# Both tiled attention stages of layer 0 on 32x32 tiles, values two sequences wide, outputs selected by a copy and a predicated copy

**Trace summary.** How to read it: one execution, slowest core, us unless ns; L and a number is a source line. 1 busy time by engine, 2 the same in 40 slices (tenths; PEclk the granted TensorE clock), 3 DMA queues, 4 the chain that set the end, 5 groups by cost and what they waited for, 6 DMA issues and landing times.

```text
span 239.5 us, 8332 instructions
## 1 busy us (share of the span) xinstructions
PE 226.2 (94%) x3336; PEld 195.3 (82%) x3336; DVE 163.4 (68%) x494; ACT 130.6 (55%) x321; POOL 70.3 (29%) x102
## 2 busy tenths in 40 slices
PE   7899999999999999999999999999999999995784
PEld 6557989787988898888988898889888988794772
DVE  5897665587757784687558775778478746677573
ACT  2557433466735665565646773666465565664341
POOL 6400240304343164315422343316431642102100
PEclk9999679999999999999999999999999999999599
DMA  6962100230022400250024101330123002400002
GB/s 212 358 153 51 43 3 7 57 93 28 0 41 49 135 0 20 52 148 0 5 50 120 44 0 40 57 122 0 26 51 99 0 11 50 117 3 0 3 0 88
DMA packets 16030, 13.97 MB, mean 58 GB/s; under 512 B 3600, under 2 KB 15504, under 8 KB 16016
## 3 DMA queue, kind: packets, MB, share of 16 engines
q1 hardware_dynamic: 14480, 11.88, 19.5%
q10 hardware_dynamic: 1536, 1.90, 2.5%
HBM read 7.47 MB, written 2.10 MB: 40 GB/s over the span
## 4 chain that ended last, share of the span: by engine, by line
PE 79%; DVE 8%; issue 4%; ACT 2%; SPq 2%; POOL 1%; DMA 1%; POOLq 0%; DVEq 0%
PE bank L947 46%; PE bank L1049 8%; PE bank L1238 4%; PE bank L1027 4%; PE bank L1058 3%; DVE kv L636 3%; PE bank L954 2%; SPq L246 2%; PE bank L981 1%; PE bank L986 1%; PE bank L1127 1%; PE bank L1405 1%; DMA v_wide<-k_v 1%; PE bank L1103 1%; PE bank L1147 1%
## 5 line engine op out<-in xcount | busy, mean ns | idle before, releaser
L304 POOL TENSOR_TENSOR rstd<-var_eps,minus_half 128x2 f32<-128x2 f32 x16 | 11.3, 706 | 89.4 <-DVE var_eps L619 89.4
L381 ACT ACTIVATE k_v<-bank 128x512 f32<-128x512 f32 x32 | 19.0, 598 | 33.5 <-PE bank L947 30.2
L392 ACT ACTIVATE kv<-bank,head_scale 128x256 f32<-128x256 f32 x64 | 25.1, 479 | 4.9 <-PE bank L1027 4.9
L295 POOL TENSOR_TENSOR xt_lo<-xn,xn_hi 128x256 fp32r<-128x256 f32 x14 | 18.6, 1343 | 19.9 <-DVE xn_hi L628 19.9
L373 ACT ACTIVATE xn<-bank,nbias,rstd 128x256 f32<-128x256 f32 x28 | 14.3, 563 | 16.2 <-DVE nbias L624 16.0
L636 DVE TENSOR_TENSOR kv<-bank,block_mask 128x512 f32<-128x512 f32 x32 | 20.6, 684 | 2.1 <-PE bank L1027 2.0
L1049 PE MATMUL bank<-kv,q 64*32 64x128 f32 x1024 | 19.6, 282 | 1.7 <-DVE kv L636 1.1
L1027 PE MATMUL bank<-v_wide,k_v 64*32 64x128 f32 x1024 | 18.6, 273 | 1.0 <-issue 0.6
L1049 PEld LDWEIGHTS bank<-kv,q 64*32 64x32 f32 x1024 | 15.1, 108 | 4.7 <-issue 4.7
L598 DVE BATCH_NORM_STATS2 moments<-bank 128x6 f32<-128x256 f32 x32 | 12.2, 422 | 9.7 <-PE bank L954 7.7
L402 ACT ACTIVATE o_even<-bank,parity 128x256 f32<-128x256 f32 x32 | 13.5, 476 | 9.1 <-PE bank L1049 9.0
(11 more groups left out here) (233 smaller groups left out, 691.5 us busy)
## 6 DMA issues: line engine op xcount, KB each, us to landing
v_wide<-k_v SPq DMA_DIRECT2D x122, 32.0 KB, 2.0
x_res<-in_x_dram SPq DMA_DIRECT2D x8, 256.0 KB, 3.0
x_in<-in_x_dram SPq DMA_DIRECT2D x7, 256.0 KB, 3.2
out_dram<-y_out SPq DMA_DIRECT2D x7, 256.0 KB, 2.9
wqkv_in<-in_L_conv_w_qkv_dram SPq DMA_DIRECT2D x2, 384.0 KB, 6.3
wqkv_in<-in_L_conv_w_qkv_dram ACTq DMA_DIRECT2D x2, 384.0 KB, 7.7
wl<-in_L_conv_Wk_dram ACTq DMA_DIRECT2D x1, 256.0 KB, 3.5
wl<-in_L_conv_Wq_dram SPq DMA_DIRECT2D x1, 256.0 KB, 4.1
```

The costliest lines, as they stand in the source:

```text
L295: pool.tensor_tensor(xt_lo[:, c, :].rearrange("p (w h) -> p w h", w=SIDE), by_axis(xn[0][:, c, :], 0), by_axis(xn_hi[0][:, c, :].bitcast(F ...
L381: act.activation(k_v[:, axis, t, :, :].rearrange("p i d -> p (i d)"), src[:, :], ACT.Copy).then_inc(kv_taken, 1)
L392: last = act.activation(kv[axis][:, 1, :, :, :, head // 2, own].rearrange("p t c s e -> p (t c s) e"), kv_bank[1][:, :].rearrange("p (a e) ...
```

**Old kernel.**

| what | value |
|---|---|
| median of 3 runs | 241.47 us (240.19 to 243.38) |
| span of the profiled execution | 239.5 us |
| mean granted TensorE clock | 0.971 of full speed |
| TensorE matmul busy | 226.2 us, 94% of the span |
| VectorE busy | 163.4 us, 68% |
| ScalarE busy | 130.6 us, 55% |
| chain that ended last | TensorE 79%, VectorE 8%, issue 4%, ScalarE 2% |

**Task.**

```python
def _self_attention(x, w_qkv, w_out, heads):
    q, k, v = jnp.split(x @ w_qkv, 3, axis=-1)          # then split into heads
    dots = jnp.einsum('bhie,bhje->bhij', q, k) * d ** (-0.5)
    out = jnp.einsum('bhij,bhje->bhie', dots, v)
    return out.transpose(0, 2, 1, 3).reshape(b, t, d) @ w_out
...
x = x + L0(_gn(x))      # L0: attention along columns + attention along rows
x = x + L1(_gn(x))      # softmax attention along rows and columns, not touched
```

**Change tried.**

`key_value` and `queries` run on tiles of 32 rows by 32 columns. Values are placed two sequences wide (64 columns instead of 128), K'V is kept for two heads at a time, and each stage has 64 matmuls of 64 columns in place of 32 of 128. Each group of 32 rows writes a bank of its own, and the K'V parts and the output parts of a stage alternate in the same four banks; so `key_value` waits for all four projections to be taken and, on axis 0, for the outputs of axis 1 to be taken, and the transposed outputs go to other banks. Masking has half the elements, and the outputs are taken by one ScalarE copy of 512 elements a partition and one VectorE predicated copy over it.

```diff
-NEAR = SEQS // HALVES
+NEAR = QUAD // SIDE
+FIRST = 4
+BLOCKS = TT * CC
+SPAN = NEAR * PAIR
...
-        head_scale = sb("head_scale", [P, FOUR // HEAD])
+        head_scale = sb("head_scale", [P, PAIR // HEAD])
         head_i = sb("head_i", [P, 1], INT32)
         head_f = sb("head_f", [P, 1])
-        parity = sb("parity", [P, 2])
         ident = sb("ident", [P, P])
         group_avg = sb("group_avg", [P, P])
-        block_mask = sb("block_mask", [P, FOUR])
+        block_mask = sb("block_mask", [P, SPAN])
...
+        odd_gate = sb("odd_gate", [P, 2])
...
-        kv = [sb(f"kv{axis}", [P, HALVES, TT, CC, NEAR, 2, PAIR]) for axis in range(2)]
-        o_even = sb("o_even", [P, HALVES, TT * CC, FOUR])
+        kv = [sb(f"kv{axis}", [P, QUADS * BLOCKS, SPAN]) for axis in range(2)]
+        o_cols = sb("o_cols", [P, CC, TOKENS])
         o_tok = sb("o_tok", [P, 2, TT, DIM])
+        odd_mask = sb("odd_mask", [P, TT * DIM], INT32)
...
-        bank = [ctx.enter_context(nc.psum_tensor(f"bank{i}", [P, 512], FP32)) for i in range(8)]
+        near_banks = [ctx.enter_context(nc.psum_tensor(f"bank{i}", [P, 512], FP32)) for i in range(2)]
+        tiled = ctx.enter_context(nc.psum_tensor("tiled", [P, PAIRS, 512], FP32))
+        far_banks = [ctx.enter_context(nc.psum_tensor(f"bank{i}", [P, 512], FP32)) for i in (6, 7)]
+        bank = near_banks + [tiled[:, g, :] for g in range(PAIRS)] + far_banks
         trans_bank, stat_bank = bank[0], bank[1]
-        kv_bank = bank[2:4]
-        qkv_bank = bank[4:6]
-        ot_bank = bank[2:4]
+        tiled_parts = tiled[:, :, :].rearrange("p g (m i a) -> p (g m) i a", m=BLOCKS, i=2)
+        kv_part, o_part = tiled_parts[:, :, 0, :], tiled_parts[:, :, 1, :]
+        ot_bank = [bank[1], bank[3]]
         y_bank, t_bank = bank[6], bank[7]
         last_y_bank, last_x_bank, last_t_bank = bank[2], [bank[6], bank[3]], [bank[0], bank[2]]
         last_s_bank, last_at_bank, last_pv_bank = [bank[3], bank[0]], [bank[2], bank[6]], [bank[7], bank[3]]
-        o_last = o_even[:, :, :, :].rearrange("p h m a -> p (h m a)").rearrange("p (c n) -> p c n", c=CC)
+        o_last = o_cols[:, :, :]
...
-            place_v(0, 1, range(NEAR, SEQS))
+            place_v(0, 1, range(FIRST, SEQS))
...
-                for head in range(FOUR // HEAD):
-                    own = slice(head % 2 * HEAD, (head % 2 + 1) * HEAD)
-                    last = act.activation(kv[axis][:, 1, :, :, :, head // 2, own].rearrange("p t c s e -> p (t c s) e"),
-                                          kv_bank[1][:, :].rearrange("p (a e) -> p a e", e=PAIR)[:, :, own], ACT.Copy,
-                                          scale=head_scale[:, head:head + 1])
+                for head in range(PAIR // HEAD):
+                    own = slice(head * HEAD, (head + 1) * HEAD)
+                    last = act.activation(kv[axis][:, 2 * BLOCKS:, :].rearrange("p m (s e) -> p m s e", s=NEAR)[:, :, :, own],
+                                          kv_part[:, 2 * BLOCKS:, :].rearrange("p m (s e) -> p m s e", s=NEAR)[:, :, :, own],
+                                          ACT.Copy, scale=head_scale[:, head:head + 1])
                 last.then_inc(kv_masked_act, 1)
 
             def take_even(b, axis):
 
                 act.wait_ge(o_ready, 2 * b + 2 - axis)
-                for r in range(HALVES):
-                    src = qkv_bank[r][:, :].rearrange("p (m s a) -> p m s a", m=TT * CC, s=2)
-                    act.activation(o_even[:, r, :, :], src[:, :, 0, :], ACT.Copy, scale=parity[:, 0:1]).then_inc(o_even_done, 1)
+                act.activation(o_tok[:, axis, :, :].rearrange("p t (c g a) -> p g (t c) a", c=CC, g=PAIRS),
+                               o_part.rearrange("p (g m) a -> p g m a", g=PAIRS)[:, :, :, 0:PAIR], ACT.Copy).then_inc(o_even_done, 1)
...
-                for s in range(NEAR):
+                for s in range(FIRST):
...
-                for pair in range(2):
-                    last = dve.tensor_tensor(kv[axis][:, 0, :, :, :, pair, :].rearrange("p t c s e -> p (t c s) e"),
-                                             kv_bank[0][:, :].rearrange("p (a e) -> p a e", e=PAIR),
-                                             block_mask[:, pair * PAIR:(pair + 1) * PAIR].unsqueeze(1).broadcast_to([P, TT * CC * NEAR, PAIR]),
-                                             ALU.mult)
-                last.then_inc(kv_masked, 1)
+                dve.tensor_tensor(kv[axis][:, 0:2 * BLOCKS, :], kv_part[:, 0:2 * BLOCKS, :],
+                                  block_mask[:, :].unsqueeze(1).broadcast_to([P, 2 * BLOCKS, SPAN]), ALU.mult
+                                  ).then_inc(kv_masked, 1)
 
             def take_odd(b, axis):
 
-                for r in range(HALVES):
-                    dve.wait_ge(o_even_done, 4 * b + 2 * (1 - axis) + r + 1)
-                    src = qkv_bank[r][:, :].rearrange("p (m s a) -> p m s a", m=TT * CC, s=2)
-                    last = dve.scalar_tensor_tensor(
-                        o_tok[:, axis, :, :].rearrange("p t (c h a) -> p (t c) h a", c=CC, h=HALVES)[:, :, r, :],
-                        src[:, :, 1, :], parity[:, 1:2], o_even[:, r, :, :], ALU.mult, ALU.add)
-                last.then_inc(o_done, 1)
+                dve.wait_ge(o_even_done, 2 * b + 2 - axis)
+                dve.memset(odd_gate[:, axis:axis + 1], 0.0)
+                dve.copy_predicated(o_tok[:, axis, :, :].rearrange("p t (c g a) -> p g (t c) a", c=CC, g=PAIRS),
+                                    odd_mask[:, :].rearrange("p (g m a) -> p g m a", g=PAIRS, a=PAIR),
+                                    o_part.rearrange("p (g m) a -> p g m a", g=PAIRS)[:, :, :, PAIR:SPAN]).then_inc(o_done, 1)
...
-            dve.tensor_scalar(head_scale[:, :], ji[:, 0, 0:FOUR // HEAD], head_f[:, :], None, ALU.is_equal)
-            dve.tensor_scalar(block_mask[:, :], ji[:, 1, 0:FOUR], head_f[:, :], None, ALU.is_equal)
-            const(dve.tensor_copy(parity[:, 1:2], par_i[:, :]))
-            dve.tensor_scalar(parity[:, 0:1], parity[:, 1:2], -1.0, 1.0, ALU.mult, ALU.add).then_inc(consts_ready, 1)
+            dve.tensor_scalar(head_scale[:, :], ji[:, 0, 0:PAIR // HEAD], head_f[:, :], None, ALU.is_equal)
+            for s in range(NEAR):
+                dve.tensor_scalar(block_mask[:, s * PAIR:(s + 1) * PAIR], ji[:, 1, 0:PAIR], head_f[:, :], None, ALU.is_equal)
+            dve.tensor_copy(odd_mask[:, :], par_i[:, :].broadcast_to([P, TT * DIM])).then_inc(consts_ready, 1)
...
-                pe.wait_ge(kv_taken, TILES * b + TT * (2 - axis))
+                pe.wait_ge(kv_taken, TILES * (b + 1))
+                if axis == 0:
+                    pe.wait_ge(o_done, 2 * b + 1)
                 pe.wait_ge(v_placed[axis], 16 * SEQS * (b + 1))
                 carry()
                 for t in range(TT):
                     for c in range(CC):
-                        for r in range(HALVES):
-                            rows = slice(FOUR * r, FOUR * (r + 1))
-                            first = (t * CC + c) * P
+                        m = t * CC + c
+                        for g in range(QUADS):
+                            rows = slice(g * QUAD, (g + 1) * QUAD)
                             for pair in range(PAIRS):
                                 channels = slice(c * P + pair * PAIR, c * P + (pair + 1) * PAIR)
-                                last = pe.matmul(kv_bank[r][pair * PAIR:(pair + 1) * PAIR, first:first + P],
+                                last = pe.matmul(kv_part[pair * PAIR:(pair + 1) * PAIR, g * BLOCKS + m, :],
                                                  k_v[rows, axis, t, 0, channels], v_wide[rows, axis, t, :, channels], start=True, stop=True)
...
-                if axis == 1:
-                    pe.wait_ge(kv_taken, TILES * (b + 1))
-                else:
-                    pe.wait_ge(o_done, 2 * b + 1)
                 carry()
                 for t in range(TT):
                     for c in range(CC):
-                        for r in range(HALVES):
-                            rows = slice(FOUR * r, FOUR * (r + 1))
-                            to = (t * CC + c) * 2 * FOUR
+                        m = t * CC + c
+                        for g in range(PAIRS):
+                            rows = slice(g * PAIR, (g + 1) * PAIR)
                             for quad in range(QUADS):
                                 first = t * P + quad * QUAD
-                                pair = 2 * (quad % 2)
-                                last = pe.matmul(qkv_bank[r][quad * QUAD:(quad + 1) * QUAD, to:to + 2 * FOUR],
+                                last = pe.matmul(o_part[quad * QUAD:(quad + 1) * QUAD, g * BLOCKS + m, :],
                                                  q[rows, axis, c, first:first + QUAD],
-                                                 kv[axis][rows, quad // 2, t, c, pair:pair + 2, :, :], start=True, stop=True)
```

(5 more changed lines are left out.)

**Outcome.** New time over old: 1.092, so slower.

The changed kernel takes 265.17 us (median of 4 runs, 263.23 to 269.43). The kernel before, run again beside it on the same chip, takes 242.3 us (median of 4), and the ratio is 1.092 with a 95% interval of 1.0835 to 1.1004.

What follows compares the result with a forecast made beforehand. The prediction took TensorE to bound the loop. From 241.5 us it subtracted 6.4 us for shorter stages and 2.6 us for the mask wait, and added 0.5 us for a new wait: about 233 us, range 222 to 246 us.

Steps and rivals of the forecast that it cites:

- The pace of a stage: Tiled stages on TensorE: 128 half-width records start 5.5 ns apart, 0.2 us less a stage, 6.4 us over 32 stages.
- two-column records on the old tiles: Existing TensorE trace rows: eight last 0.24 us where one lasts 0.17, so 10 ns apart at worst.
- The prediction's own sentence for a slower outcome: Records on 32x32 tiles issuing no faster than 10 ns apart give 251 us; chance of over 2% slower 0.17.
- Masking: Masking halves; the second query stage loses its 0.18 us mask wait in each pass, 2.6 us saved in all.
- The new wait and the copies: Second key-value stage waits for the taken outputs, 0.5 us charged in all; taking the outputs stays about as long.
- What bounds the kernel: In the loop, TensorE is busy 25.41 of 25.60 us a pass, so only shortening its own order counts.

**Why the prediction was wrong.**

The main cause of the 9% is the number of instructions that TensorE has to issue. The change halves the columns of a tiled matmul and doubles their number, and the time of a stage goes by the number: about 10 of the 23.3 us of added span. The other 13 us are nearly all lost where the longer program is run for the first time. Doubling the number alone, on the old 64x32 tiles with none of the rest of the change, made the kernel before take 270.8 us against 242.8. Halving it again in the changed kernel, with all its waits, banks and copies but half of the attention left out, took it back to 238.8 us.

- **The pace of a stage.** The prediction reckoned with 3.5 ns from one record to the next if the columns set the pace and 10 ns at worst if the issue of records does, and took 5.5 ns between them: 0.2 us saved in each of 32 stages, 6.4 us in all. That is the step that failed. The records start 9.8 ns apart, a stage takes 1.41 us to the next instruction (118.70 to 120.11 us) where it took 1.08 us (102.19 to 103.27 us), and a settled loop pass (the third or a later one) is 1.28 us longer. Over eight batches this is about 8 x 1.28 = 10 us lost. A warning was in the rows that the prediction read: two-column records on the old tiles, 10 ns apart, had next to no columns and so showed the price of a record by itself. The prediction used them as the bad end of a range, and then chose a number below them that no row showed. That the bad end came within 0.2 ns is in part luck: on the old tiles, with each matmul cut in two, a record of 64 columns takes 12.8 ns, and only the smaller tile brings it to 9.8.
- **What was left out.** The prediction's own sentence for a slower outcome had the mechanism of the pace right, 10 ns a record, and gave 251 us. The kernel took 265 us. The missing part is 23.3 us of span less the 10 us of pace, about 13 us. Beyond 1.28 us of pace in each, the start lost 4.0 us, the first loop pass 7.4 us and the last batch 1.0 us, all code that is run for the first time; the second pass lost 0.7 us, where TensorE waits 0.8 us for placed values, before 0.3 us. The first loop pass takes 35.18 us and the third, with the same instructions, 27.12 us. The program is longer by 0.10 MB of code, fetched in six more transfers of 16 KB. TensorE stops for up to 2.34 us in the first pass, for 6.3 us in all in place of 1.0, and after the longest stop its clock stands at 1.2 GHz from about 64 to past 72 us. An estimate of the shares: the stops cost 6.3 - 1.0 = 5.3 us more; the mean granted clock lacked 0.058 of full speed over 262.8 us, before 0.029 over 239.5 us, so the slower clock cost up to 0.058 x 262.8 - 0.029 x 239.5 = 8.3 us more. No term of the prediction was about the length of the program. That it is the length, and not the number of records run, is shown by writing each stage as a loop: 10 transfers as before, a first pass of 29.22 us beside a third of 29.37 us, full clock. (That kernel took 270.3 us in all, since the loops themselves lengthen each stage; so it also uses up its code more slowly.) The page "Runtime: NRT & Kernel Launch" of the Trainium skill, section "Instruction fetch mechanics", says that blocks of 16 KiB are fetched while the one before runs and that crossing into the next is mostly hidden. The trace agrees on the block and shows it not hidden where a stage uses up a block in 1.4 us.
- **Masking.** That masking halves and that the second query stage stops waiting for it was right: VectorE spends one multiplication of 0.69 us instead of two, and the wait is gone. The 2.6 us that the prediction's sum took for it were too many, though: it charged 1.3 us for seven passes and as much again for the start and the last batch, but the trace before has this wait six times, 1.1 us in all, and none outside the loop.
- **The new wait and the copies.** Half a microsecond was charged for the wait of the key-value stage on the taken outputs; it was 0.2 us, once. The predicated copy takes 0.739 us for 512 elements a partition, and the copy before it 0.600 us. That these were harmless was right: with half of the records left out and all these waits and copies in place, the kernel took 238.8 us.
- **What bounds the kernel** was right as well, and argued against the change: ScalarE and VectorE lost 14 and 10 us of busy time and the kernel gained nothing, because TensorE's order got longer.

Why a record costs 9.8 ns stays open. It is not the columns in the main, since halving them to 32 left 1.28 of 1.47 us; and not the order of the row groups, since swapping the loops changed 0.01 us. Weight loads and multiplications always came in pairs, so no run tells which of the two sets it. The page "TensorE: Matmul & The Clock Gate" of the Trainium skill, section "Measured speedup vs the span model", gives about 4 ns for each further tile. Here each record, a load and a multiplication in a stage of 128, took 9.8 ns.

**What to carry to other kernels.**

Count the instructions of a tiled stage before the columns: where the interval between records hardly changes with their width, twice as many matmuls of half the width are a loss. A first price of a record can be read from the narrowest matmuls that the trace already has, and a number below it needs a row of its own. And when an unrolled program grows, compare the first pass of its loop with a later one: in this kernel a longer first pass with idle time marked "issue" was the fetching of code, and a slower clock came on top.

**What the runs showed of the hardware.**

- The interval between records in a settled stage (a late loop pass, at full clock) was 13.8 ns on 64x32 tiles with 128 columns, 12.8 ns there with 64, 9.8 ns on 32x32 tiles with 64, and about 8.5 ns there with 32 (1.28 us for 128 records of about 0.2 us). Half the columns is worth 1.0 to 1.3 ns.
- TensorE stopped for up to 2.34 us in code run for the first time, while transfers of 16384 bytes on the code queue took 0.9 to 1.5 us each; the same code ran without such stops from the second loop pass on.
- Behind the stop of 2.34 us the granted clock was 0.50 for over 8 us. The first loop pass lost more than its stops: beside the third pass TensorE was idle for 4.0 us more, and busy for 4.1 us more with the same instructions.
- A predicated copy of 512 elements a partition out of PSUM took 739 ns, a multiplication of as many 692 ns.
